# Attention value sum: GpSimd adds heads 4-7's products to heads 0-3's in one of four rows, and TensorE accumulates four transposes there instead of eight

**Trace summary.** How to read it: one execution, slowest core, us unless ns; L and a number is a source line. 1 busy time by engine, 2 the same in 40 slices (tenths; PEclk the granted TensorE clock), 3 DMA queues, 4 the chain that set the end, 5 groups by cost and what they waited for, 6 DMA issues and landing times.

```text
span 25999.8 us, 417659 instructions
## 1 busy us (share of the span) xinstructions
PE 22362.5 (86%) x126340; PEld 17215.7 (66%) x126340; DVE 18617.9 (72%) x22541; ACT 16031.6 (62%) x31745; POOL 15408.6 (59%) x7633
## 2 busy tenths in 40 slices
PE   7898888988889888898888988889888898888888
PEld 6566666666666666666666666666666666666666
DVE  7677776777767777677676676766767667676676
ACT  6565665656656566565665656656566665666656
POOL 6565565655656656566565665655656556566565
PEclk9999999999999999999999999999999999999999
DMA  1111111111111111111111111111111111101111
GB/s 22 38 26 38 25 25 38 26 38 25 25 38 26 38 25 25 38 26 38 25 26 37 27 38 27 25 36 27 38 29 23 36 27 38 31 21 36 29 36 31
DMA packets 952915, 796.01 MB, mean 31 GB/s; under 512 B 70450, under 2 KB 861138, under 8 KB 951604
## 3 DMA queue, kind: packets, MB, share of 16 engines
q1 hardware_dynamic: 951668, 780.04, 13.5%
HBM read 138.57 MB, written 134.22 MB: 10 GB/s over the span
## 4 chain that ended last, share of the span: by engine, by line
PE 45%; DVE 23%; ACT 9%; issue 9%; DMA 5%; SPq 4%; DVEq 2%; POOL 2%; ACTq 0%; POOLq 0%
DVE arena L953 6%; PE ps L369 5%; DVE parts L947 5%; DMA arena<-arena 4%; PE ps L1146 3%; PE ps L337 3%; SPq L1341 3%; DVE ps L500 3%; PE ps L384 2%; PE ps L621 2%; PE ps L1030 2%; PE ps L1190 2%; PE ps L1032 2%; PE ps L420 2%; PE ps L913 2%
## 5 line engine op out<-in xcount | busy, mean ns | idle before, releaser
L993 POOL TENSOR_TENSOR arena<-arena 128x1152 f32<-128x1152 f32 x2080 | 5638.8, 2747 | 558.6 <-ACT arena L981 532.3
L1314 POOL TENSOR_TENSOR parts<-arena,vectors 64x520 fp32r<-64x520 f32 x2048 | 2894.8, 1413 | 3827.8 <-ACT parts L1204 3748.5
L581 POOL TENSOR_TENSOR arena<-arena 128x1024 f32<-128x1024 f32 x2048 | 3975.5, 1976 | 146.7 <-DVE arena L533 146.7
L981 ACT ACTIVATE arena<-ps 128x512 f32<-128x512 f32 (+1 forms) x6240 | 2779.0, 528 | 1640.3 <-DVE arena L953 1268.8
L569 POOL TENSOR_TENSOR arena<-arena 128x1024 f32<-128x1024 f32 x1024 | 2394.2, 2360 | 2064.7 <-ACT arena L447 1804.1
L947 DVE TENSOR_REDUCE parts<-ps 128x128 fp32r<-128x1152 f32 x2080 | 2849.0, 1370 | 379.2 <-PE ps L913 376.2
L913 PE MATMUL ps<-parts 128*128 128x128 f32 x18720 | 2772.9, 294 | 312.3 <-ACT parts L963 299.1
L953 DVE TENSOR_REDUCE arena<-arena 128x128 f32<-128x1152 f32 x2080 | 2842.4, 1367 | 1.0
L1146 PE MATMUL ps<-parts,w_conv 128*128 128x512 f32 x9216 | 2755.3, 445 | 7.6 <-DVE parts L1264 7.6
L913 PEld LDWEIGHTS ps<-parts 128*128 128x128 f32 x18720 | 2490.1, 199 | 343.7 <-ACT parts L963 301.8
L929 PE MATMUL ps<-tables,arena 128*128 128x128 f32 x18720 | 2420.7, 275 | 78.4 <-POOL arena L993 78.4
(11 more groups left out here) (172 smaller groups left out, 48930.5 us busy)
## 6 DMA issues: line engine op xcount, KB each, us to landing
arena<-arena SPq DMA_DIRECT2D x2048, 128.0 KB, 2.5
x_chan<-x_dram SPq DMA_DIRECT2D x512, 256.0 KB, 4.3
out_dram<-x_chan SPq DMA_DIRECT2D x512, 256.0 KB, 3.9
arena<-arena SPq DMA_DIRECT2D x384, 152.0 KB
arena<-arena SPq DMA_DIRECT2D x128, 384.0 KB, 8.4
arena<-arena SPq DMA_DIRECT2D x384, 108.0 KB, 2.7
arena<-arena SPq DMA_DIRECT2D x64, 512.0 KB, 5.1
arena<-arena SPq DMA_DIRECT2D x64, 480.0 KB, 7.1
```

Of the source, the lines that this page charges most:

```text
L581: pool.tensor_tensor(pv[:, r], pb[:, r].unsqueeze(4).broadcast_to(shape), v[:, r].unsqueeze(2).broadcast_to(shape), ALU.mult).then_inc(s_p ...
L981: act.activation(e[:, t0:t0 + n_taps], l[:, t0:t0 + n_taps], ACT.Exp).then_inc(s_filt_exp, 1)
L993: pool.tensor_tensor(d, e, win, ALU.mult).then_inc(s_filt_products, 1)
L1314: pool.tensor_tensor(lay3(XW2[mu % 2], XPW)[part_], x_rows, vec_of("unit")[part_].unsqueeze(2).broadcast_to([C, 4, XPW]), ALU.mult).then_i ...
```

**Old kernel.**

| what | before |
|---|---|
| time, median of 3 runs | 25974.48 us (25974.03 to 25987.92) |
| the profiled execution, its own time | 26001.89 us |
| its span | 25999.8 us |
| TensorE matmul busy | 22362.5 us (86%) |
| VectorE busy | 18617.9 us (72%) |
| ScalarE busy | 16031.6 us (62%) |
| GpSimd busy | 15408.6 us (59%) |
| mean granted TensorE clock | 0.92 |
| GpSimd products of L581, 2048 instructions | 3975.5 us |
| GpSimd products of L569, 1024 instructions | 2394.2 us |

**Computes.**

```python
x_norm = _layernorm(jnp.transpose(x, (0, 2, 3, 1)), g1, b1)
Q, K, V = (x_norm.reshape(-1, C) @ Wq/Wk/Wv).reshape(B, H, W, nh, hd).transpose(0, 3, 1, 2, 4)   # nh = hd = 8
scores = jnp.einsum('bnhwd,bmhwd->bnmhw', Q, K) / hd ** 0.5
attn = jax.nn.softmax(scores, axis=2)
a = jnp.einsum('bnmhw,bmhwd->bnhwd', attn, V)          # the sum over m is what the change touches
x_attn = a.transpose(0, 2, 3, 1, 4).reshape(B, H, W, nh * hd) @ W_O
y = relu(x_norm + x_attn)
y = relu(y @ ffn1_w.T + ffn1_b) @ ffn2_w.T + ffn2_b
out = relu(layernorm(y, g2, b2) + x)
```

**Modification.** For row 0 of each chunk, GpSimd adds, in place, the products of value heads 4 to 7 to those of heads 0 to 3 (a 128 x 512 addition), after it has issued the products of row 1. TensorE waits for that sum by a new semaphore and accumulates four transposes for row 0; rows 1 to 3 keep eight. So a chunk has 28 transposes instead of 32, and GpSimd has five instructions where it had four at that place.

```diff
+        s_pv_paired = sem("s_pv_paired")
...
+        PAIRED_ROW = 0
...
                 for r in rows:
                     pe.wait_ge(s_pv_products, im * (NCH * RPC) + RPC * c + r + 1)
-                    for m in range(NH):
+                    if r == PAIRED_ROW:
+                        pe.wait_ge(s_pv_paired, im * NCH + c + 1)
+                    for m in range(NH // 2 if r == PAIRED_ROW else NH):
                         i = pe.matmul(bank(BANK_SUM, W, r * W), pvv[:, r, m], IDN, start=(r == 0 and m == 0),
                                       stop=(r == RPC - 1 and m == NH - 1), is_transpose=True, skip_group_check=True)
...
+                pairs = PV[(u - 2) % 2].rearrange("p (h m r c) -> p h r m c", h=2, r=RPC, m=NH // 2)[:, :, PAIRED_ROW]
                 for r in range(RPC):
                     pool.tensor_tensor(pv[:, r], pb[:, r].unsqueeze(4).broadcast_to(shape),
                                        v[:, r].unsqueeze(2).broadcast_to(shape), ALU.mult).then_inc(s_pv_products, 1)
+                    if r == PAIRED_ROW + 1:
+                        pool.wait_ge(s_pv_products, im * (NCH * RPC) + RPC * c + PAIRED_ROW + 1)
+                        pool.tensor_tensor(pairs[:, 0], pairs[:, 0], pairs[:, 1], ALU.add).then_inc(s_pv_paired, 1)
```

**Predicted.** The prediction took TensorE's in-order queue and ScalarE together to bound the steady attention step, not GpSimd. 0.38 us x about 13 effective chunks of 16 x 32 images = 158 us gave 25815 us, range 25740 to 25925.

**Effect.** The edit hardly moved the run time (-0.36%).

| what | before | after |
|---|---|---|
| time, median of 7 runs each, same chip | 25987.92 us | 25892.19 us |
| ratio, 95% interval | | 0.9964 [0.9954, 0.9974] |
| span of the profiled execution | 25999.8 us | 25890.4 us |
| steady attention step | 14.02 us | 13.70 us |
| GpSimd busy | 15408.6 us | 16040.2 us |

What follows compares the result with a forecast made beforehand.

Steps and rivals of the forecast that it cites:

- The cause of the gain: Steady attention step: four of sixteen transposes (1.75 us) go from right ahead of the variance matmul, 0.44 us.
- The gain per step: Steady attention step: 0.38 us of the 0.44 us saved was to be gained.
- the cap: Variance matmul: can't move up more than about 0.38 us, as it overwrites the bank ScalarE's earlier Ln reads until 231.63.
- handshake: Between the Ln's end and the variance matmul's load: 0.05 us taken for it.
- The number of steps: Attention stage: about 13 effective chunks of 16, in each of 32 images, at 0.38 us a step.
- The addition on GpSimd: GpSimd, each chunk: a 128x512 addition of 1.3 to 1.6 us, making 13.8 to 14.1 us a step against 13.7 wanted.
- lag: GpSimd falls behind by 0.1 to 0.4 us per chunk, mostly absorbed by over 4 us of slack.
- The strongest way to slower: GpSimd's addition takes 2.5 us, a step 15.0 us, slack gone after four chunks: 26230 us; slower had chance 0.08.

**Why the prediction was right, and where it was wrong.**

**The cause of the gain: right.** The prediction said that sixteen transposes stand in TensorE's queue right ahead of the variance matmul on which ScalarE and then VectorE wait, so that four fewer of them shorten the steady attention step. The step fell from 14.02 to 13.70 us, and by the traces the attention stage lost 99 us in 32 images; the runs have 96 us less of 25,988. That the place in the queue makes the gain, and not TensorE's work as such, was shown by saving the same four transposes behind the variance matmul (the same change made to row 2 instead of row 0): the step stayed at 14.02 us and the ratio to the kernel before was 1.0008 [0.9999, 1.0018].

**The gain per step: the cap was named, its handshake was mis-sized.** The prediction allowed 0.38 us of the 0.44 us, because the variance matmul must not overwrite its PSUM bank before ScalarE's Ln of the previous variance has read it, and gave the handshake 0.05 us. It is 0.11 us: in the changed kernel the Ln ends at 227.84 + 0.69 = 228.53 us and the load of the matmul's weights starts at 228.64 us. (0.05 us passed, in the trace of the kernel before, between the end of a ScalarE result in SBUF and the weight load that waited for it: 238.28 + 0.66 = 238.94 to 238.99 us.) The load had stood 0.43 us behind the Ln's end before the change (231.63 to 232.06 us), so a step gave 0.43 - 0.11 = 0.32 us. With the variance written to another bank, and so without this wait, the step was 13.59 us. The Trainium skill, page "PSUM — Partial Sum Buffer", section "PSUM bank collisions raise a hardware error", wants accesses of two engines to one bank ordered by a semaphore, by bank and partition quadrant and not by address. The kernel's wait is of that kind; no run here shows what would happen without it.

**The number of steps: the term that failed most.** The prediction counted 13 of 16 chunks with the full gain. The stage's lead up to the 13th chunk's ReLU is 3.02 us, as much as 3.02 / 0.32 = 9.4 full steps. Of the 15 steps between the starts of an image's 16 chunks (ScalarE's square of the first layer norm), steps 3 to 5 have the same length in both kernels (13.54, 13.06, 14.05 us), steps in which the pipeline isn't full yet; step 7 took 13.70 us before the change already and didn't gain (the bank wait held it there: with the variance in another bank it took 13.06 us), and steps 8 to 10 took 13.87, 13.97 and 14.04 us, growing towards the steady length. One steady step was read and multiplied, with no row for the 13; the start times of all 16 chunks would have shown it. In numbers per image: 0.38 x 13 = 4.94 us forecast; 0.06 x 13 = 0.8 us less by the handshake, 0.32 x 3.6 = 1.15 us less by the count, and 3.0 us are left, 96 us in 32 images.

**The addition on GpSimd: size nearly right, lag wrong, one cost left out.** Forecast were 1.3 to 1.6 us for it; it took 1.28 us. From that the prediction had GpSimd at 13.8 to 14.1 us a step and falling behind by 0.1 to 0.4 us per chunk. Where it works without a gap it takes 13.59 us from one step's start to the next: the rows that were added up (4.69 + 7.77 us, and 1.28 us make 13.74 us) overlap at their ends. 13.59 us are under the 13.70 us of the step, so it catches up instead of falling behind. In the first image it starts on the 6th chunk 1.5 us after ScalarE has copied its input, having fallen behind in the early steps, some of which are shorter than 13.59 us, and on the 13th chunk 0.29 us after, as before the change (0.28 us). GpSimd isn't the bound: with the addition left out, and the four transposes saved all the same, the step was 13.70 us again, with GpSimd idle 1.28 us of it. The strongest way to slower, an addition of 2.5 us, did not come about.

What the sum left out is the pipeline's end: there TensorE waits for GpSimd's rows, 0.8 us in one piece before the last row of each of the last two chunks, and the lead shrinks from 3.02 us at the 13th chunk to 2.01 us at the 16th. Without the addition the 16th chunk came 1.46 us earlier. This cost didn't show in the time, because the tail behind it, from the last chunk's attention ReLU to the last pixel copy, took 24.19 us instead of 25.27 us. That two omitted terms of about 1 us per image cancelled was luck, not part of the forecast.

**What to carry to other kernels.**

In a step bound like this one, a transpose or matmul saved is worth something only ahead of the instruction for which another engine waits; a chain that gives one engine 100% of a stage doesn't tell which of its instructions those are, and the idle times that the other engines charge to it do. When the saving runs into the next wait, look for what shares a buffer or PSUM bank there, and take the handshake from a wait of the same kind in the trace. Multiply a steady step's gain by the number of steps that really have the steady length, and count the pipeline's end apart, where a moved instruction on a third engine can come to light.

**What the runs showed of the hardware that was not expected.**

The end of the attention stage runs partly at TensorE's lower clock, and for how long differs between the kernels. These are windows from the 16th chunk's ReLU to the last pixel copy in the first image: length, then busy times of PE, PEld, DVE, ACT and POOL, then the granted clock. The kernel before, the changed one, the one without the addition (with the four transposes saved), and the one with the addition alone (with all eight transposes kept):

```profile
287.17:312.51 25.34, 15.03 (x31) 5.41 (x30) 5.28 (x7) 15.59 (x25) 0.00 (x0) 0.76 0.00 0
```

```profile
284.44:308.67 24.23, 14.65 (x31) 5.37 (x30) 5.27 (x7) 15.68 (x24) 0.00 (x0) 0.81 0.00 1
```

```profile
285.91:311.27 25.36, 15.06 (x31) 5.43 (x30) 5.27 (x7) 15.56 (x24) 0.00 (x0) 0.76 0.00 1
```

```profile
287.66:311.19 23.53, 13.23 (x31) 4.49 (x30) 5.27 (x7) 15.57 (x24) 0.00 (x0) 0.84 0.00 0
```

VectorE and ScalarE do the same work in nearly the same time; TensorE's busy time differs by up to 1.8 us. Mean over 32 images:

| | 16th chunk after, us | its last step, us | granted clock in the tail | tail, us |
|---|---|---|---|---|
| before | 246.55 | 10.47 | 0.761 | 25.27 |
| changed | 244.54 | 11.48 | 0.812 | 24.19 |
| without the addition | 243.08 | 10.27 | 0.771 | 24.95 |
| addition alone | 247.17 | 11.48 | 0.830 | 23.70 |
| row 2 in place of row 0 | 247.63 | 11.98 | 0.825 | 23.84 |
| variance in its own bank | 243.18 | 10.83 | 0.770 | 25.06 |

The last step (median distance of the 15th and 16th chunk's ReLU) is, where GpSimd adds, the one in which TensorE waits for GpSimd's last rows. In the three kernels where it is long, 11.48 to 11.98 us, the clock in the tail behind it was 0.81 to 0.83 and the tail 23.7 to 24.2 us; in the three where it is short, 10.27 to 10.83 us, the clock was 0.76 to 0.77 and the tail 25.0 to 25.3 us. So leaving the addition out, or moving the variance to another bank, brought the last chunk 1.46 and 1.36 us earlier than in the changed kernel, and the tail gave 0.76 and 0.87 us of it back. The mean lengths follow the mean clock in all six kernels; the two levels are 1.2 and 2.4 GHz.

That the length of the last step causes this is not shown, and inside one kernel it does not hold. Without the addition the last step is 10.26 or 10.27 us in every image, yet four of the 32 tails take 23.3 us at a clock of 0.84 to 0.85, six take 24.5 us and the other 22 take 25.3 to 25.5 us, both at about 0.76. An image with each of the first two lengths:

```profile
1092.01:1115.30 23.29, 12.99 (x31) 4.49 (x30) 5.27 (x7) 15.51 (x24) 0.00 (x0) 0.84 0.00 1
```

```profile
2702.79:2727.28 24.49, 14.19 (x31) 5.04 (x30) 5.27 (x7) 15.58 (x24) 0.00 (x0) 0.76 0.00 1
```

So the same instructions behind the same last step can take 2 us more or less, and tails with the same mean clock differ by 0.9 us, so the mean clock alone does not set the length either. What decides it was not found. The other stages, whose code is the same in all kernels, varied between 538.18 us (addition alone, mean granted clock there 0.916) and 539.75 us (variance in its own bank, 0.911) per image. 1.6 us x 32 = 50 us of difference are of the size of the effects studied here, and what sets them was not found. So of the last 0.1 to 0.2% of a time in this kernel, only the part that a step's length explains can be put down to an edit.
